# A second attention whose key step, inputs' read and layer-norm sums change places

### What is the reference?

```python
x = x + attn_a(layernorm(x));  x = x + ffn(layernorm(x))
x = x + attn_b(layernorm(x));  x = x + ffn(layernorm(x))

def attn_b(x):                       # shared key and value
    q = rope((x @ wq.T) heads);  k = rope(x @ wk);  v = x @ wv
    w = softmax(where(causal, -inf, q k^T / sqrt(8)))
    return (w @ v) @ wo.T
def ffn(x):                          # x_prev: x shifted by one token
    xr, xk = mu_r * x + (1 - mu_r) * x_prev, mu_k * x + (1 - mu_k) * x_prev
    return sigmoid(xr @ W_r.T) * (square(relu(xk @ W_k.T)) @ W_v.T)
```

### What does the change do?

For jobs whose next job is of attention b: the kv step goes from unit 4 to unit 2 and VectorE empties it in unit 3, ahead of its add_attention; Pool makes the key's parts ahead of the feed-forward's root and rows; SP reads the inputs back right behind their write, ahead of the keys' way through DRAM; VectorE's layer-norm sums for a coming job are taken at the end of the pass before, with Pool's next_inputs behind them, and the gate of the feed-forward is computed behind the first two diagonals of the next pass.

```diff
@@ aux_steps
     if nxt:
-        steps += [(4, "kv", BOTH)]
+        steps += [(2, "kv", BOTH)]
@@ SP, stack(n), a job of attention b
                 write_turned(n - 1)
+                read_turned(n - 1)
 
                 sp.wait_ge(parts_done[KP], n + 1)
@@ SP, loop over jobs
                     stack(n + 1)
-                    read_turned(n)
+                    if kind_of(n + 1) == "A":
+                        read_turned(n)
@@ Pool, loop over jobs
-                if n and n + 2 < JOBS:
+                if 0 < n < B:
                     next_inputs(n)
...
                 elif nxt:
                     roped_query(n + 1)
+                    shared_key(n + 1)
                 if n:
                     root("post", n)
                     ln_normalise(pool, "post", (n - 1) % B, n)
...
-                elif nxt:
-                    shared_key(n + 1)
-                    if n < B:
-                        square(n + 1)
+                elif nxt and n < B:
+                    square(n + 1)
...
                 if n == 0:
                     next_inputs(n)
+                if n + 1 >= B and n + 3 < JOBS:
+                    next_inputs(n + 1)
                 if n:
                     add_gated(n)
@@ VectorE, job_a
+                    if u == 14 and nxt == "B":
+                        pre_sums(n + 1)
+                        ln_variance("pre", n + 4)
@@ VectorE, job_b
                     diagonal(n, u, 0)
-                    if u == 0 and pre:
-                        pre_sums(n)
                     if u == 2:
                         turn_o(n - 1)
                     if u == 4:
                         post_sums(n)
-                    if u == 5 and nxt:
-                        rope_key(n)
+                    if u == 5 and pre:
+                        turn_pre(n)
...
                     diagonal(n, u, 1)
-                    if u == 0 and pre:
-                        ln_variance("pre", n + 3)
+                    if u == 0 and n > B:
+                        gate_ffn(n - 1)
...
                     if u == 3:
+                        if nxt:
+                            rope_key(n)
                         add_attention(n)
                     if u == 4:
                         ln_variance("post", n)
-                    if u == 5 and pre:
-                        turn_pre(n)
...
                     if u == 10:
                         scale_o(n, 0)
-                    if u == 11:
-                        gate_ffn(n)
+                        if n + 3 < JOBS:
+                            pre_sums(n + 1)
+                            ln_variance("pre", n + 4)
+                if final:
+                    gate_ffn(n)
```

### What did one profiled run look like?

One profiled execution on the slowest core, in us unless ns is written; L12 is line 12 of the kernel. 1 busy time (PEld: TensorE's weight loads), 2 busy tenths in 40 slices (PEclk: granted clock), 3 DMA queues, 4 the chain that ended last, 5 costly groups with the idle time before them and its releaser, 6 DMA issues.

```text
span 530.2 us, 11554 instructions
## 1 busy us (share of the span) xinstructions
PE 483.2 (91%) x4423; PEld 189.1 (36%) x4423; DVE 387.8 (73%) x1072; ACT 422.9 (80%) x488; POOL 315.5 (60%) x365
## 2 busy tenths in 40 slices
PE   9789999989999999899999988998898889889895
PEld 7522233323333233233322333333333333334344
DVE  3557787887768878877787686868686868676676
ACT  3389998989989889898898887878687867767852
POOL 5654565785666747856574476767675757363311
PEclk9899999999999999999999999999899999999999
DMA  6832032230231312403301111121212121210000
GB/s 254 251 115 74 30 125 46 81 108 14 101 100 52 123 26 85 117 1 120 80 34 39 21 62 32 61 52 62 51 61 52 61 52 61 53 42 22 11 21 23
DMA packets 62778, 36.81 MB, mean 69 GB/s; under 512 B 33120, under 2 KB 59904, under 8 KB 62592
## 3 DMA queue, kind: packets, MB, share of 16 engines
q1 hardware_dynamic: 61328, 34.98, 21.7%
q10 hardware_dynamic: 1392, 1.05, 0.6%
HBM read 9.40 MB, written 5.64 MB: 28 GB/s over the span
## 4 chain that ended last, share of the span: by engine, by line
PE 46%; DVE 15%; POOL 10%; ACT 10%; SPq 7%; DMA 7%; issue 4%; ACTq 1%; DVEq 0%; POOLq 0%
PE o_bank L1012 18%; ACT probs L806 9%; POOL post_normed L545 5%; PE scores L952 4%; PE scores L955 4%; DMA pre_xt<-turned_dram 4%; PE aux_bank L896 3%; PE aux_bank L917 3%; DVE scores L1127 3%; SPq L611 2%; SPq L617 2%; SPq L586 2%; DMA keys_dram<-key_parts 2%; PE aux_bank L925 2%; PE aux_bank L922 2%
## 5 line engine op out<-in xcount | busy, mean ns | idle before, releaser
L806 ACT ACTIVATE probs<-scores 128x1024 f32<-128x1024 f32 (+1 forms) x448 | 404.6, 967 | 83.5 <-DVE scores L1127 67.1
L1127 DVE TENSOR_TENSOR scores<-scores,pack_fold 128x256 f32<-128x256 f32 x256 | 106.2, 426 | 54.9 <-PE scores L955 52.8
L1012 PE MATMUL o_bank<-probs,v_heads 128*32 128x512 f32 x1024 | 136.4, 604 | 4.3 <-DVE o_blocks L1214 4.3
L1012 PE MATMUL o_bank<-probs,v_shared 128*32 128x512 f32 (+3 forms) x1024 | 89.5, 445 | 0.0
L955 PE MATMUL scores<-stack 32*128 32x256 f16 (+3 forms) x512 | 66.4, 298 | 3.2 <-DMA stack<-parts 2.7
L968 PE MATMUL scores<-stack 32*128 32x256 f16 (+3 forms) x512 | 44.9, 305 | 13.4 <-ACT probs L806 12.3
L1127 DVE TENSOR_TENSOR scores<-scores,pack_rest 128x256 f32<-128x256 f32 x128 | 50.5, 422 | 9.0 <-PE scores L968 8.1
L952 PEld LDWEIGHTS scores<-stack 32*128 32x128 f16 x384 | 16.4, 91 | 103.4 <-ACT probs L806 91.4
L689 POOL TENSOR_TENSOR residual<-gated,residual 128x512 f32<-128x512 f32 x15 | 19.3, 1287 | 55.7 <-DVE gated L1266 55.7
L952 PE MATMUL scores<-stack 32*128 32x256 f16 (+2 forms) x384 | 47.8, 278 | 3.1 <-ACT probs L806 2.8
L545 POOL TENSOR_SCALAR pre_normed<-residual,pre_moments,pre_rstd 128x128 f32<-128x128 f32 x60 | 48.1, 812 | 2.6 <-POOL pre_rstd L670 2.5
(11 more groups left out here) (163 smaller groups left out, 661.0 us busy)
## 6 DMA issues: line engine op xcount, KB each, us to landing
stack<-parts SPq DMA_DIRECT2D x154, 128.0 KB, 2.1
turned_dram<-blocks_turned SPq DMA_DIRECT2D x13, 256.0 KB, 2.2
pre_xt<-turned_dram SPq DMA_DIRECT2D x52, 64.0 KB, 2.6
pack_rest<-pack_rest_dram SPq DMA_DIRECT2D x1, 1821.0 KB, 10.1
out_dram<-residual SPq DMA_DIRECT2D x7, 256.0 KB, 2.3
stack<-keys_dram SPq DMA_DIRECT2D x32, 32.0 KB
stack<-parts ACTq DMA_DIRECT2D x6, 128.0 KB, 2.6
pack_fold<-pack_fold_dram SPq DMA_DIRECT2D x1, 576.0 KB, 6.0
```

The lines of the kernel that those rows point to most:

```text
L806: act.activation(dst, src, ACT.Exp, scale=scale / (LIFT * LIFT)).then_inc(exp_done, 1)
L1012: last = pe.matmul(o_bank[32 * j:32 * j + 32, q0:S], v, probs[:, g % 4, j, col:col + S - q0], start=first, stop=final and kt == 3)
L1127: dve.tensor_tensor(blocks, blocks, table_ap(table, 2), op).then_inc(diag_done, 1)
```

### How long did it take before?

| | |
|---|---|
| median of 3 runs | 528.54 us (528.4 to 530.48) |
| profiled execution | 531.96 us, its span 530.2 us |
| granted TensorE clock, mean | 0.988 |
| TensorE busy | 483.2 us (91%) |
| ScalarE busy | 422.9 us (80%) |
| VectorE busy | 387.8 us (73%) |
| GpSimd busy | 315.5 us (60%) |

### What did the forecast say?

No engine was full; a loop of waits through SP set the period. Gains of 0.75, 0.2 and 0.3 less 0.8 made 0.45 us a job, 3 us over seven jobs: 528.5 to about 525.5 us, range 520 to 530.

### Faster or slower?

New time over old: 1.0111, so slower.

The changed kernel takes 534.98 us (533.23 to 536.0), the kernel before beside it 528.47 us: a ratio of 1.0111, 95% interval 1.0072 to 1.0151. It is slower by 1.1%, where 525.5 us was forecast.

The account below looks back on a forecast made before the run.

Parts of the forecast that it names:

- The forecast's loop: Waits in the second attention: q, wo, Pool's rows, key's parts, SP's keys, inputs' read, next q; about 26.6 us a job.
- gain ahead of q: Before q and the first exponentials: earlier inputs' read saves 0.75 us a job, moved sums and gate 0.2 plus 0.3.
- price of the early key: At wo on TensorE: wo waits until rope_key empties the bank, costing about 0.8 us a job.
- keys would start no earlier: On SP: keys behind a write's landing and four issues leave near 422.9 us, against 422.83 before; loop no shorter there.
- way to the slower side: wo's wait and keys behind the inputs' read cost 1.5 us a job against 1 won: 532 us; slower had chance 0.2.

### Why was the prediction wrong?

The forecast was 525.5 us in a range of 520 to 530; the kernel took 535. (q, wo, post_xt and ffn_v are TensorE's steps on the shared bank, in this order; a piece of a job is the time from the start of one to the start of the next.) The forecast's loop was the right one, and a gain ahead of q came in about the size forecast. What failed was the other side of the sum: the price of the early key was mis-sized, 0.8 us a job for 1.2, and a second cost of 0.77 us a job, on VectorE's o_tok, stood in it at nothing.

- **The gain ahead of q held, but not by the moves it was ascribed to.** Forecast: with the inputs read ahead of the keys q finds its input (0.75 us a job), and with the sums and the gate moved the first scores get through VectorE sooner (0.5). Measured: from one job's ffn_v to the next q 4.12 us instead of 5.27, 1.15 us won. The key step alone moved gave 4.39, so 0.88 of it comes from the early key, which the forecast had only as a cost. The sums and the gate on top of it, with SP's old order, gave the other 0.27, and nothing when moved alone (5.29). The read ahead of the keys added nothing: with SP's old order put back, the distance stayed 4.12 us and the time 535.1 us. That either the early key or the early read frees q from its wait is shown; they don't add up.

- **The price of the key was mis-sized.** Forecast: "by the old positions TensorE stands for about 0.8 us" before wo. Measured with the key step alone moved: TensorE stood 1.12 us, and wo came 5.39 us behind q instead of 4.18 in an undisturbed job, 1.21 us later; with the whole change it stood 1.9 us, as o_tok's 0.77 comes on top. From the end of o_t to wo it was 0.15 us and is 1.34 in the changed kernel, because the third unit's two diagonals (0.64 us until the next operation) and rope_key (0.7) stand between. The trace of before had this: there the diagonals begin at 412.36 us and take 0.73, the key's operations overlap to 0.7, and wo began at 412.58, so 1.2 us comes out and not 0.8. wo had been standing for o_t already, so nothing covered it. Moved alone, the key step made the kernel 1.6% slower; 0.95 us a job of that is the key's parts ahead of the rows on Pool (wo to post_xt 9.24 us), which the whole change avoids. With the key step put back from the whole change, q to wo lost 1.20 us, but the keys then left SP behind the inputs' read, the first scores waited 1.1 us a job for them, and the kernel was still 1.0% slower than before.

- **A term was missing: VectorE's o_tok beside Pool's query.** o_tok is the attention's output scaled by its row sums; wo waits for it, turned into o_t. Taking next_inputs out of the head of Pool's pass leaves Pool idle when the query's shuffle ends. Pool then begins its first tensor_tensor on the query 0.18 us ahead of VectorE's o_tok, which takes 1.19 us instead of 0.43 and ends 0.28 us behind Pool's. o_tok took 1.2 us in three of seven jobs of the kernel before already; now it does in all. With o_tok computed before q the changed kernel went from 1.1% to 0.25% slower (0.9996 to 1.0053), 0.7% faster than the changed kernel with SP's old order, timed in the same set, and the sums and the gate alone went from 0.4% slower to 0.8% faster. This is 0.7 to 1.2% of the time, some 3.5 to 6 us. It holds a little more than the collision, as the exchange of the two calls also takes o_tok itself from behind q, which is worth 0.23 us a job where there is no collision; the exchange in the otherwise unchanged kernel before was not run.

- **The forecast that the keys would start no earlier** had no effect here: in the changed kernel no score waited for a key, with either order on SP. It did name the right danger, as the run with the key put back shows. The way to the slower side that the forecast gave (532 us) put the loss on wo's wait and on the keys behind the read; the first was there, the second wasn't, and o_tok was in neither.

The main cause, then: the change took 1.15 us a job off the stretch ahead of q, and put 1.97 us on the stretch between q and wo (6.15 us instead of 4.18), 1.20 by emptying the key behind the diagonals and ahead of wo, and 0.77 by o_tok's collision. wo to post_xt and post_xt to ffn_v (8.3 and 8.8 us) didn't move, so the difference of 0.8 us went into the period: 27.34 to 27.61 us in all jobs, where undisturbed jobs of before took 25.99 to 26.94. Over seven jobs that is an estimated 5.7 us, from 528.5 to 534.2, against 535.0 measured. The two parts of the loss add up in the traces (4.18, 4.96 with the collision alone, 5.39 with the key alone, 6.15 with both), and each was run by itself. Against the one profiled execution of before, its slower jobs included, the account gives only 2 us; how the 6.5 us between the medians split into the parts is not settled beyond that, since Pool's order and the key's lateness change along with each.

### What carries over to other kernels?

Count a move across a shared bank from what the next user of the bank waits for now: if it is waiting already, everything put ahead of it costs in full. When work is moved off an engine, ask what that engine will now start earlier, and beside what. Two moves that remove the same wait don't pay twice: here the early key and the early read each freed q, and together they won no more than the early key. Each part of a change that doesn't need the others should be timed alone: here the sums and the gate, with one more exchange of two calls, were 0.8% faster than the kernel before.

### What did the runs show of the hardware?

VectorE's tensor_tensor of two SBUF operands (o_blocks and inv_sum into o_tok, 128x256) takes 0.42 to 0.45 us alone and 1.18 to 1.20 when Pool has begun a tensor_tensor 0.18 us before it. In the Trainium skill, "SBUF — State Buffer", section "Who interferes with whom", a VectorE instruction with two SBUF inputs contends with a GpSimd instruction that reads SBUF; the port pair that the two share is called an exclusive lock there, and the order of issue decides who is blocked. The trace agrees for Pool's tensor_tensor. It does not for Pool's tensor_scalar, which reads SBUF as well: with the key step alone moved, o_tok began at 416.46 us in the middle of Pool's normalising and took 0.43. VectorE's timeline, then Pool's:

```profile
416.46 0.43 DVE L1223 TENSOR_TENSOR o_tok<-o_blocks,inv_sum 128x256 f32<-128x256 f32 x1
```

```profile
414.27 3.27 POOL L545 TENSOR_SCALAR pre_normed<-residual,pre_moments,pre_rstd 128x128 f32<-128x128 f32 x4 [0.18 <-POOL pre_rstd L670]
```

In two jobs of the kernel before, TensorE's clock was also low from q to wo: 0.69 on average, between the levels of 1.2 and 2.4 GHz, and one of these jobs took 27.64 us. TensorE had stood 0.67 and 1.01 us for the inputs ahead of these two; ahead of two other jobs it had stood 0.62 and 1.18 us, and the clock stayed at 1.00, so the wait alone doesn't tell which. Both of the slow stretches took 5.48 us with o_tok at 1.2 us. A job of the sums and the gate with o_tok ahead of q, with o_tok at 0.42 us, took 5.48 us as well at the same clock, where its undisturbed jobs took 3.95. So at the low clock the collision doesn't show, and the clock costs that kernel 1.5 us in this stretch. Stretches of before (undisturbed, and at the low clock), then of that kernel:

```profile
408.40:412.58 4.18, 4.02 (x34) 1.14 (x35) 3.04 (x8) 2.23 (x4) 4.16 (x5) 1.00 0.05 14
380.76:386.24 5.48, 5.48 (x35) 1.30 (x35) 3.75 (x8) 2.17 (x3) 5.31 (x6) 0.69 0.00 1
```

```profile
459.22:464.70 5.48, 5.48 (x35) 1.31 (x35) 3.11 (x8) 1.77 (x4) 2.29 (x2) 0.69 0.16 45
```
